# Small work on TensorE in the softmax phase, cut into token halves and single key blocks and spread behind the units of shifted scores

**Trace summary.** The page is one execution under the profiler, slowest core; times in us unless marked ns, Lnnn a source line. Parts: engine busy times, 40 slices in busy tenths (PEclk is TensorE's granted clock), DMA queues, the critical chain, the costliest instruction groups (busy, mean ns, idle before and its releaser), DMA issues.

```text
span 1103.6 us, 41270 instructions
## 1 busy us (share of the span) xinstructions
PE 993.5 (90%) x18240; PEld 484.9 (44%) x18240; DVE 870.4 (79%) x1536; ACT 796.4 (72%) x882; POOL 438.4 (40%) x411
## 2 busy tenths in 40 slices
PE   1498999989899898989989899998989989898996
PEld 0134435444453444435444443544445354443534
DVE  8787888777878877887887888777797887788671
ACT  0278687786868768687786868768686876868783
POOL 3543172623517153261724427163251715326121
PEclk9699999999999999999999999999999999999998
DMA  1664827457384655838456482745748465573730
GB/s 59 132 126 101 161 48 165 96 108 148 83 156 68 142 104 106 168 54 169 84 119 127 101 167 46 154 95 108 155 74 160 73 143 103 107 157 55 153 61 21
DMA packets 114171, 122.96 MB, mean 111 GB/s; under 512 B 19053, under 2 KB 80877, under 8 KB 113886
## 3 DMA queue, kind: packets, MB, share of 16 engines
q1 hardware_dynamic: 113994, 120.33, 54.4%
HBM read 10.24 MB, written 4.19 MB: 13 GB/s over the span
## 4 chain that ended last, share of the span: by engine, by line
PE 59%; DVE 29%; ACT 4%; issue 3%; POOL 3%; SPq 0%; DMA 0%; ACTq 0%; DVEq 0%; POOLq 0%
PE ring L923 13%; DVE part_max L687 7%; PE g_bank L935 7%; DVE gated L719 7%; PE u_bank L935 6%; PE chunks L903 6%; PE g_bank L975 4%; PE u_bank L975 4%; ACT arena L540 3%; PE ring L959 3%; PE u_bank L862 3%; POOL gated L461 2%; DVE v_dg L677 2%; DVE xn L612 2%; PE g_bank L869 2%
## 5 line engine op out<-in xcount | busy, mean ns | idle before, releaser
L555 ACT ACTIVATE arena<-ring 128x1024 f32<-128x1024 f32 x512 | 498.0, 1021 | 226.0 <-PE ring L923 225.9
L461 POOL TENSOR_TENSOR gated<-gated 128x512 f32<-128x512 f32 x128 | 174.6, 1364 | 430.7 <-DVE gated L719 428.3
L687 DVE TENSOR_REDUCE part_max<-chunks 128x16 f32<-128x1024 f32 (+1 forms) x256 | 278.7, 1089 | 67.8 <-PE chunks L903 64.8
L923 PE MATMUL ring<-t_st,w_st 99*32 99x512 bf16 x4096 | 276.9, 382 | 0.4 <-ACT arena L555 0.3
L540 ACT ACTIVATE arena<-ring 128x1024 f32<-128x1024 f32 (+1 forms) x256 | 217.2, 926 | 35.3 <-PE ring L959 35.1
L923 PEld LDWEIGHTS ring<-t_st,w_st 99*32 99x32 bf16 x4096 | 113.1, 96 | 188.1 <-issue 98.3
L935 PE MATMUL u_bank<-arena,weights 128*32 128x512 f32 x1024 | 136.6, 601 | 0.0
L935 PE MATMUL g_bank<-arena,weights 128*32 128x512 f32 x1024 | 135.7, 602 | 0.0
L959 PE MATMUL ring<-q_st,k_st 64*64 64x64 bf16 (+2 forms) x4096 | 100.5, 218 | 32.8 <-ACT arena L540 29.5
L719 DVE SCALAR_TENSOR_TENSOR gated<-g_bank,first,gated 128x512 f32<-128x512 f32 x128 | 95.8, 748 | 27.6 <-PE g_bank L935 26.5
L719 DVE SCALAR_TENSOR_TENSOR gated<-u_bank,first,gated 128x512 f32<-128x512 f32 x128 | 95.8, 749 | 25.7 <-PE u_bank L935 23.7
(11 more groups left out here) (112 smaller groups left out, 1144.0 us busy)
## 6 DMA issues: line engine op xcount, KB each, us to landing
gated<-gates SPq DMA_DIRECT2D x256, 256.0 KB, 5.5
t_st<-t_parts SPq DMA_DIRECT2D x96, 128.0 KB, 4.5
q_st<-q_parts SPq DMA_DIRECT2D x96, 128.0 KB
k_st<-k_parts SPq DMA_DIRECT2D x96, 128.0 KB, 2.7
xt<-in_x SPq DMA_DIRECT2D x16, 256.0 KB, 4.9
y<-in_x SPq DMA_DIRECT2D x16, 256.0 KB, 3.3
out<-y SPq DMA_DIRECT2D x16, 256.0 KB, 5.6
q_st<-m_parts SPq DMA_DIRECT2D x192, 4.0 KB, 1.7
```

The lines of the kernel that those rows point to most:

```text
L461: nc.gpsimd.tensor_tensor(gated[:, 2 * j, :], gated[:, 2 * j, :], gated[:, 2 * j + 1, :], ALU.add).then_inc(halves_added, 1)
L555: nc.scalar.activation(hid[:, gi % G_RING, :, :], ring[:, gi % 2, :, :], ACT.Gelu).then_inc(hid_ready, 1)
L687: nc.vector.tensor_reduce(part_max[:, g % 4, to:to + 2 * n].rearrange("p (a n) -> p a n", a=2), src, AX.X, ALU.max).then_inc(s_free, 1)
L923: ins = mm(ring[32 * q:32 * (q + 1), gi % 2, a, :], w1_st[:, t * P + 32 * q:t * P + 32 * (q + 1)], t_st[p][:, h, :], start=True, stop=True)
```

**Old kernel.**

| | us |
|---|---|
| median of 3 runs (lowest to highest) | 1109.26 (1109.21 to 1112.82) |
| the profiled execution: time, span of the trace | 1105.66, 1103.6 |
| busy: TensorE / VectorE / ScalarE / GpSimd | 993.5 / 870.4 / 796.4 / 438.4 |
| one softmax phase, 614.7 to 633.4: length, TensorE busy, ScalarE busy | 18.70, 15.69, 16.76 |

**Reference program.**

```python
xn = layernorm(x)
# attention, per head: block 0 against all keys, block i against blocks i, i-1, i+1
out0 = softmax(q0 @ k.T * scale) @ v
outw = softmax(where(valid, qi @ kw.T * scale, -inf)) @ vw
attn = concat(out0, outw) @ Wo + bo
# experts, per token and head
t = (xn @ Wm + bm).reshape(-1, 16)
topw, topi = top_k(softmax(t @ expert_emb), 2)
eo = einsum(gelu(einsum(t, W1) + b1), W2) + b2
ffn = (take(eo, topi) * topw).sum(1).reshape(...) @ Wo2 + bo2
return x + attn + ffn
```

**Patch.** In the softmax phase `second` and `combine` take a slice of the tokens, so that a half of each can be issued alone, and `attend(0, ...)` is called for single key blocks. Each such piece stands behind one unit (g, n) of shifted scores, where before the pieces stood whole behind both units of a group. The order changes too: the last `second` goes from behind group 1 to behind (2,1) and (3,0), `combine(0)` from behind group 2 to behind (1,1) and (2,0), and `combine(1)` from behind group 4 to behind (5,1) and (6,1). The last three key blocks stand behind the last unit, where before two stood. ScalarE copies the combined bank out between the two exponentials of group 7, where before it did so behind group 6.

```diff
-SECONDS_AT = {0: (13, 14), 1: (15,)}
...
                         nc.scalar.activation(prob_half[g // 4][:, g % 4, at:at + UNIT_WIDTH[n]], src,
                                              ACT.Exp).then_inc(prob_ready, 1)
+                        if g == 7 and n == 0:
+                            act.wait_ge(c_full, uses.full("comb"))
+                            nc.scalar.activation(combT[:, :], c_bank[:, :], ACT.Identity).then_inc(c_free, 1)
                     if more and g == 2:
                         gate_exp(logits_free)
-                    if g == 6:
-                        act.wait_ge(c_full, uses.full("comb"))
-                        nc.scalar.activation(combT[:, :], c_bank[:, :], ACT.Identity).then_inc(c_free, 1)
...
-            def second(n):
+            def second(n, tok=slice(0, N)):
...
-                claim(("sec", n))
-                pe.wait_ge(hid_ready, hid_s.at(2 * n + 2))
+                if tok.start == 0:
+                    claim(("sec", n))
+                    pe.wait_ge(hid_ready, hid_s.at(2 * n + 2))
...
-                    ins = mm(banks[at][32 * a:32 * (a + 1), :], w2_sb[:, t, :], hid[:, slot, a % 2, :],
+                    ins = mm(banks[at][32 * a:32 * (a + 1), tok], w2_sb[:, t, :], hid[:, slot, a % 2, tok],
                              start=True, stop=True)
-                ins.then_inc(full[at], 1)
+                if tok.stop == N:
+                    ins.then_inc(full[at], 1)
...
-            def combine(group):
+            def combine(group, tok):
...
-                    ins = mm(c_bank[32 * q:32 * (q + 1), :], head_sum[:, group, :], gated[:, 8 * group + 2 * q, :],
-                             start=(group == 0), stop=(group == 1), skip_group_check=True)
-                if group == 1:
+                    ins = mm(c_bank[32 * q:32 * (q + 1), tok], head_sum[:, group, :], gated[:, 8 * group + 2 * q, tok],
+                             start=(group == 0 and tok.start == 0), stop=(group == 1), skip_group_check=True)
+                if group == 1 and tok.stop == N:
                     ins.then_inc(c_full, 1)
...
                         shifted(g, n, p)
-                    for n in SECONDS_AT.get(g, ()):
-                        second(n)
-                    if g == 2:
-                        combine(0)
-                    if g == 4:
-                        combine(1)
-                        pe.wait_ge(prob_ready, prob_s.at(8))
-                    if g >= 4:
-                        attend(0, [2 * (g - 4), 2 * (g - 4) + 1])
+                        if (g, n) == (0, 1):
+                            second(PAIRS - 3)
+                            second(PAIRS - 2)
+                        if (g, n) == (1, 1):
+                            combine(0, early_half)
+                        if (g, n) == (2, 0):
+                            combine(0, late_half)
+                        if (g, n) == (2, 1):
+                            second(PAIRS - 1, early_half)
+                        if (g, n) == (3, 0):
+                            second(PAIRS - 1, late_half)
+                        if (g, n) == (4, 1):
+                            pe.wait_ge(prob_ready, prob_s.at(8))
+                            attend(0, [0, 1])
+                        if (g, n) == (5, 0):
+                            attend(0, [2])
+                        if (g, n) == (5, 1):
+                            combine(1, early_half)
+                        if (g, n) == (6, 0):
+                            attend(0, [3])
+                        if (g, n) == (6, 1):
+                            combine(1, late_half)
+                        if (g, n) == (7, 0):
+                            attend(0, [4])
+                        if (g, n) == (7, 1):
+                            attend(0, [5, 6, 7])
```

More of the change, by code:

```diff
@@ L934, in second @@
                     slot = (2 * n + a // 2) % G_RING
-                    ins = mm(banks[at][32 * a:32 * (a + 1), :], w2_sb[:, t, :], hid[:, slot, a % 2, :],
+                    ins = mm(banks[at][32 * a:32 * (a + 1), tok], w2_sb[:, t, :], hid[:, slot, a % 2, tok],
                              start=True, stop=True)
-                ins.then_inc(full[at], 1)
-            def combine(group):
-                if group == 0:
-                    claim("comb")
-                pe.wait_ge(halves_added, added_s.up(FH // 2))
+                if tok.stop == N:
+                    ins.then_inc(full[at], 1)
+            def combine(group, tok):
+                if tok.start == 0:
+                    if group == 0:
+                        claim("comb")
+                    pe.wait_ge(halves_added, added_s.up(FH // 2))
                 for q in range(4):
-                    ins = mm(c_bank[32 * q:32 * (q + 1), :], head_sum[:, group, :], gated[:, 8 * group + 2 * q, :],
-                             start=(group == 0), stop=(group == 1), skip_group_check=True)
-                if group == 1:
+                    ins = mm(c_bank[32 * q:32 * (q + 1), tok], head_sum[:, group, :], gated[:, 8 * group + 2 * q, tok],
+                             start=(group == 0 and tok.start == 0), stop=(group == 1), skip_group_check=True)
+                if group == 1 and tok.stop == N:
                     ins.then_inc(c_full, 1)
@@ L1010, in project_out @@
                 ins.then_inc(u_full, 1)
+            early_half, late_half = slice(0, N // 2), slice(N // 2, N)
             def softmax_phase(p, more):
```

**After the run.** Run time went down by 1.5%.

| | before | after |
|---|---|---|
| median (lowest to highest), us | 1111.04 (1109.21 to 1114.34) | 1093.96 (1091.81 to 1099.21) |
| ratio, 95% interval | | 0.985 [0.9805, 0.9895] |
| span of the trace, us | 1103.6 | 1092.0 |

The kernel is faster by 17.1 us by the medians. The two traces differ by 11.6 us only, because the traced execution of the kernel before (1105.66 us) was faster than any of the four timed ones; what follows therefore compares phase with phase.

What follows compares the result with a forecast made beforehand. ScalarE's sixteen exponentials were taken to set the softmax phase's pace, TensorE only keeping the ring filled. Of about 1.8 us saved a phase, 1.1 us a batch was kept, times 16: 18 us, so 1092 us, 1083 to 1104 in 8 of 10 cases.

Steps and rivals of the forecast that it cites:

- The removed wait: Softmax phase: ScalarE's 1.65 us idle at combine(1), waiting for GpSimd, nearly all goes, plus smaller waits: about 1.8 us a phase.
- The halves: TensorE, softmax phase: every other piece becomes about half a microsecond, which the double ring covers.
- The tail: Behind the last unit: three key blocks, then gates and hidden group; this work starts some 1.3 to 1.5 us earlier.
- The keys' landing: Score chunks need restacked keys, whose unmoved DMAs land at 632.8 to 634.3; at most 1.1 to 2.6 us to gain.
- The sum: Whole run: 1.1 us a batch, times 16, makes 18 us, so 1092 us.
- The rival: Keys' landing or VectorE's gelu-start chain takes back everything; shorter matmuls cost 0.3 us a phase: 1114 us; no separate chance given.

**Why the prediction was right, and where its terms were off.**

The main cause of the gain is that combine(1), the second half of the sum over experts, no longer stands where it waits for GpSimd and holds back the shifted scores of group 5, and with them ScalarE's exponentials. Before, GpSimd's last addition ended 8.7 us after the first exponential of a phase, TensorE waited 0.80 us for it, and with combine and two key blocks behind it the exponentials lost 1.65 us in each undisturbed phase (one in which no copy comes late and TensorE's granted clock stays at 1.00). After, combine(1) starts 9.4 us after the first exponential, and the exponentials' idle time over the span fell from 35.1 to 2.2 us. Put back alone, with all other cuts kept, it made them idle 2.00 us in an undisturbed phase and the kernel 1122.7 us long, against 1094.0 with the change and 1110.0 for the kernel before beside it.

- **The removed wait** was forecast as 1.65 us and some small waits, 1.8 us together. The table load behind the last exponential comes 1.65 us earlier. The size is nearly right, and the cause is as forecast: part wait, part the pieces heaped behind it. When only the wait was brought back, with one small piece behind each unit, the exponentials lost 1.02 us at that place instead of 2.00, and the kernel took 1112.7 us; the other half came from the pieces that stood behind the wait ahead of one unit.
- **The clock** was not in the forecast. Behind the wait for GpSimd TensorE's granted clock fell to 0.50 for 3.4 us in four of 15 phases before, and each of them took 1.5 us more. With combine(1) put back it fell in nine phases, with the wait alone in five; with the change it fell in one, and in none, two and none of the softmax phases of the three other variants without that wait. So the change also removed most of these falls. Why the clock falls in some phases and not in others with the same wait the traces do not show.
- **The halves** were forecast to fit in the slack of the ring, the PSUM buffer whose two halves pass the scores to ScalarE. They do: no exponential waits in an undisturbed phase. With combine and the last `second` whole instead of in halves, two waits of 0.25 and 0.54 us appeared, the second gelu came 0.50 us later, and the kernel took 1097.6 us. So the size of the pieces is worth 0.50 of the 0.91 us that an undisturbed phase gains (3.7 us by the medians, with intervals that overlap), their place the rest.
- **The tail** was the term that was too large. The work behind the last unit (key blocks, gates, one hidden group) was forecast to start 1.3 to 1.5 us earlier, and a batch to keep 1.1 us. The key blocks do start 1.35 us earlier (13.13 instead of 14.48 us after the first exponential), but three of them stand there now instead of two, and they take 1.41 instead of 0.97 us; the forecast named the third block and took nothing off for it. So the hidden group starts 0.91 us earlier (15.50 instead of 16.41), as does the second gelu. That 1.35 and not 1.65 us reach the last unit fits TensorE's own pace: from group 5 on a pair of units with a piece behind each takes it 1.84 us where the exponentials take about 1.7, and it was busy 11.69 of 11.70 us from unit (4,1) to just behind the second gelu. Moving the key blocks one step earlier gained nothing there (1093.1 us); leaving one block out brought the second gelu from 18.47 to 18.03 us.
- **The keys' landing**, the copies by DMA that the first score chunks of the next gelu phase need, was given room for 1.1 to 2.6 us, read from a single phase. That was too generous: in another undisturbed phase of the same trace the last copy landed 17.92 us after the first exponential and the chunks started at 18.37, which leaves 0.45 us. After, in six of 15 phases, the chunks waited for the keys and started 0.09 us after they had landed, and the second gelu came 0.4 to 2.2 us late. In the run with a block left out eight phases waited, and its one execution took 1099.7 us (1109.5 for the kernel before beside it), although each undisturbed phase was shorter.
- **The sum** was 1.1 us a batch, 18 us, for 1092. Undisturbed batches gain 0.91 us, 14.6 us over 16. The medians differ by 17.1 us, the two traces by 11.6. That the medians come so close to 18 is partly luck: the removed falls of the clock added to the gain and the late keys took from it, and the forecast had neither. By the traces these are 6.1 us for the four falls before, and 8.8 us lost after, 6.5 of it to the keys and 2.0 in the one phase with late maxima and a fall. As an estimate from 1.5 us a fall, three or four more falls in the timed executions of before than in its trace would make up the 5.4 us by which their median is above the traced time; how many they had is not known.
- **The rival** that keys or VectorE take back everything would have given 1114 us. The keys take back some in some phases; nothing takes back all.

**What to carry to other kernels.**

Where an engine works in program order and feeds another through a double buffer, look for the piece that waits for a third engine: it costs its own wait and also everything that is queued between it and the next unit, here about one half each. Look at the granted clock behind that wait, too: here it fell in some of the phases, at 1.5 us each. Put such a piece behind the time at which its input is ready, and one small piece behind each unit. Then read the feeding engine's busy time from that place to the end of the phase: once it is full, as TensorE was here for 11.7 us, moving work within it gained nothing and leaving some out did, and a DMA that had slack before may have none.

**What was not expected of the hardware.**

In the run with a block left out TensorE waited 2.33 us at the score chunks; behind that wait the granted clock was 0.50 for the next 6.00 us, its lower level of 1.2 GHz, and 16 matmuls of the hidden group took 1.90 us where they take 1.05 us at full clock. There the late copy cost its own time and the slow stretch behind it: from the first gelu of that phase to the end of its gelu phase 51.8 us passed, where undisturbed ones take 46.7 us. It is not so each time: in that run the clock fell behind three of the eight waits for the keys, of 1.71, 2.08 and 2.33 us; with the change it stayed at 1.00 behind all six, the longest of them 2.04 us. The Trainium skill, page "TensorE: Matmul & The Clock Gate", section "HAM oscillation — how this bites in real kernels", tells of waits for DMA behind which TensorE starts cold again; the trace agrees, with the 0.50, though the waits in the page's example are longer. In the softmax phase the clock fell with still shorter waits just before: 0.80 us for GpSimd in the kernel before, 1.40 us for a copy in the one after.
